# Four-layer graph network: another order of the first layer's work on four engines, its product with the values in two pieces a batch

### Which function is being tuned?

```python
h = jnp.maximum(_layernorm(x, axis=-1), 0.0)
q, k, v = ((h @ W.T + b).reshape(16, 512, 4, 32).transpose(0, 2, 1, 3) for W, b in (Wq_bq, Wk_bk, Wv_bv))
attn = jnp.einsum('bhnd,bhmd->bhnm', q, k) * 32 ** -0.5
attn = jnp.where(adj[:, None, :, :] == 0, -1e9, attn)
attn = jax.nn.softmax(attn, axis=-1)
out = jnp.einsum('bhnm,bhmd->bhnd', attn, v).transpose(0, 2, 1, 3).reshape(16, 512, 128) @ Wo.T + bo
x = x + _layernorm_rsqrt(out) * gamma + beta
```

### What does the change do?

In the product with the values (`weigh`) each half of a batch is one run of 16 products instead of two runs of 8 row-tile/head products with other work between them. The calls in `step` of GpSimd, VectorE, ScalarE and TensorE stand in another order; SyncE's program is as before. On GpSimd the adjacency load stands behind the first normalisation, which stands ahead of most of the second's. On VectorE the moments of b0 open the step, and the mask stands ahead of k's low half. On TensorE the transposes of h and of the last tile of b3 open the step, ahead of the first scores. Nothing is computed differently.

```diff
--- before.py
+++ after.py
@@ -274,8 +274,6 @@
             if b0:
                 if b0.n == 0:
                     load_adj(b0)
-            if b0 and b0.n >= 1:
-                load_adj(b0)
             if b3:
                 pool.wait_ge(s["rtotal_ready"], b3.n + 1)
                 if b3.n >= 1:
@@ -287,9 +285,17 @@
                     pool.wait_ge(s["yg_ready"], b4.n)
                 post.apply_on_pool(nc, pool, yn, lambda t: y[:, t * DIM:(t + 1) * DIM], b4
                                    ).then_inc(s["yn_ready"], 1)
+            if b0:
+                norm.on_pool(nc, pool, b0, s["h_ready"], b0.n)
             if b4:
                 pool.wait_ge(s["yn_ready"], b4.n + 1)
                 nc.gpsimd.tensor_tensor(by_tile(yg[:]), by_tile(yn[:]), gamma, ALU.mult).then_inc(s["yg_ready"], 1)
+            if b0:
+                if b0.n >= 1:
+                    pool.wait_ge(s["hT_psum"], b0.n)
+                norm.apply_on_pool(nc, pool, h, x_tiles(X, b0), b0).then_inc(s["h_ready"], 1)
+            if b0 and b0.n >= 1:
+                load_adj(b0)
             if b4:
                 pool.wait_ge(s["yg_ready"], b4.n + 1)
                 nc.gpsimd.tensor_tensor(by_tile(yb[:]), by_tile(yg[:]), beta, ALU.add).then_inc(s["yb_ready"], 1)
@@ -297,12 +303,6 @@
                 pool.wait_ge(s["yb_ready"], b4.n + 1)
                 nc.gpsimd.tensor_tensor(x_rows(X, b4), x_rows(X, b4), yb[:], ALU.add
                                         ).then_inc(s["x_updated"], 1)
-            if b0:
-                norm.on_pool(nc, pool, b0, s["h_ready"], b0.n)
-            if b0:
-                if b0.n >= 1:
-                    pool.wait_ge(s["hT_psum"], b0.n)
-                norm.apply_on_pool(nc, pool, h, x_tiles(X, b0), b0).then_inc(s["h_ready"], 1)
         return lambda t, stages=None: step(found_at(t, LAGS + 1, stages))
 
     def on_dve(dve):
@@ -369,52 +369,52 @@
 
         def step(found):
             b0, b1, b2, b3 = found
+            if b3 and b3.n < BATCH - 1:
+                reciprocals(b3)
+            if b0:
+                dve.wait_ge(x_got[b0.n % 3], 16 * (b0.n // 3 + 1))
+                norm.moments_of(nc, dve, x_tiles(X, b0), b0)
             masked_scores(b2, 0, 0)
             masked_scores(b2, 0, 1)
             masked_scores(b2, 0, 2)
+            if b0:
+                norm.aggregates(nc, dve, b0)
             masked_scores(b2, 0, 3)
             masked_scores(b2, 1, 0)
-            if b3 and b3.n < BATCH - 1:
-                reciprocals(b3)
             masked_scores(b2, 1, 1)
+            evacuate(b2, 0, 1)
+            if b1:
+                low_half(b1, "q", qhi, qlo, w["bqs"][:, 0:1])
             masked_scores(b2, 1, 2)
-            evacuate(b2, 0, 1)
-            if b1:
-                low_half(b1, "q", qhi, qlo, w["bqs"][:, 0:1])
             masked_scores(b2, 1, 3)
+            masked_scores(b2, 2, 0)
+            if b1:
+                mask(b1)
+            masked_scores(b2, 2, 1)
+            evacuate(b2, 1, 1)
+            if b1:
+                low_half(b1, "k", khi, klo, w["bk"][:, 0:1])
+            masked_scores(b2, 2, 2)
+            masked_scores(b2, 2, 3)
+            masked_scores(b2, 3, 0)
             if b3:
                 divided(b3)
-            masked_scores(b2, 2, 0)
-            masked_scores(b2, 2, 1)
-            evacuate(b2, 1, 1)
-            if b1:
-                low_half(b1, "k", khi, klo, w["bk"][:, 0:1])
-            masked_scores(b2, 2, 2)
-            if b1:
-                mask(b1)
-            if b0:
-                dve.wait_ge(x_got[b0.n % 3], 16 * (b0.n // 3 + 1))
-                norm.moments_of(nc, dve, x_tiles(X, b0), b0)
-            masked_scores(b2, 2, 3)
+            masked_scores(b2, 3, 1)
+            masked_scores(b2, 3, 2)
+            if b1:
+                values(b1)
+            masked_scores(b2, 3, 3)
             evacuate(b2, 2, 1)
-            masked_scores(b2, 3, 0)
-            masked_scores(b2, 3, 1)
-            if b1:
-                values(b1)
-            if b0:
-                norm.aggregates(nc, dve, b0)
-            masked_scores(b2, 3, 2)
-            masked_scores(b2, 3, 3)
             if b3:
                 outputs(b3)
-            evacuate(b2, 3, 1)
             if b3:
                 dve.wait_ge(s["y_ready"], b3.n + 1)
                 post.moments_of(nc, dve, lambda t: y[:, t * DIM:(t + 1) * DIM], b3)
+            evacuate(b2, 3, 1)
+            if b2 and b2.n == BATCH - 1:
+                reciprocals(b2)
             if b3:
                 post.aggregates(nc, dve, b3)
-            if b2 and b2.n == BATCH - 1:
-                reciprocals(b2)
         return lambda t, stages=None: step(found_at(t, LAGS, stages))
 
     def on_act(act):
@@ -460,41 +460,41 @@
 
         def step(found):
             b0, b1, b2, b3 = found
+            if b1:
+                rectify(b1)
             evacuate(b3, 3, 2)
+            evacuate(b3, 3, 3)
             exponentials(b2, 0, 0)
-            evacuate(b3, 3, 3)
             exponentials(b2, 0, 1)
-            if b1:
-                rectify(b1)
             exponentials(b2, 0, 2)
-            evacuate(b2, 0, 0)
             exponentials(b2, 0, 3)
             exponentials(b2, 1, 0)
+            evacuate(b2, 0, 0)
             if b1:
                 high_half(b1, "q", qhi, w["bqs"][:, 0:1])
             exponentials(b2, 1, 1)
             evacuate(b2, 0, 2)
-            exponentials(b2, 1, 2)
+            evacuate(b2, 0, 3)
             if b3:
                 shares(b3)
-            evacuate(b2, 0, 3)
+            exponentials(b2, 1, 2)
             evacuate(b2, 1, 0)
+            exponentials(b2, 1, 3)
             if b1:
                 high_half(b1, "k", khi, w["bk"][:, 0:1])
-            exponentials(b2, 1, 3)
             exponentials(b2, 2, 0)
             evacuate(b2, 1, 2)
             exponentials(b2, 2, 1)
             evacuate(b2, 1, 3)
+            evacuate(b2, 2, 0)
             exponentials(b2, 2, 2)
-            evacuate(b2, 2, 0)
             exponentials(b2, 2, 3)
-            evacuate(b2, 2, 2)
             exponentials(b2, 3, 0)
             exponentials(b2, 3, 1)
+            evacuate(b2, 2, 2)
+            exponentials(b2, 3, 2)
             evacuate(b2, 2, 3)
             evacuate(b2, 3, 0)
-            exponentials(b2, 3, 2)
             exponentials(b2, 3, 3)
         return lambda t, stages=None: step(found_at(t, LAGS, stages))
 
@@ -527,24 +527,22 @@
                                            c["ident"])
             last.then_inc(s["probT_psum"], 1)
 
-        def weigh(b, half, tiles):
+        def weigh(b, half):
             if not b:
                 return
-            if tiles[0] == 0:
-                g = 4 * b.n + 2 * half + 1
-                pe.wait_ge(s["v_ready"], b.n + 1)
-                pe.wait_ge(s["probT_act"], 3 * g + ON_ACT[3])
-                pe.wait_ge(s["probT_dve"], g + 1)
-                if half == 0 and b.n >= 1:
-                    pe.wait_ge(s["oT_ready"], b.n)
-            for mt in tiles:
+            g = 4 * b.n + 2 * half + 1
+            pe.wait_ge(s["v_ready"], b.n + 1)
+            pe.wait_ge(s["probT_act"], 3 * g + ON_ACT[3])
+            pe.wait_ge(s["probT_dve"], g + 1)
+            if half == 0 and b.n >= 1:
+                pe.wait_ge(s["oT_ready"], b.n)
+            for mt in range(TILES):
                 for hd in range(HEADS):
                     last = nc.tensor.matmul(psO[hd * HDIM:(hd + 1) * HDIM, half * 2 * P:(half + 1) * 2 * P],
                                             V[:, b.par, mt * DIM + hd * HDIM:mt * DIM + (hd + 1) * HDIM],
                                             probT[:, half, mt, hd, :], start=(mt == 0), stop=(mt == TILES - 1),
                                             skip_group_check=True)
-            if tiles[-1] == TILES - 1:
-                last.then_inc(s["pv_done"], 1)
+            last.then_inc(s["pv_done"], 1)
 
         def rows_to_columns(b):
             pe.wait_ge(s["h_ready"], b.n + 1)
@@ -571,29 +569,28 @@
 
         def step(found):
             b0, b1, b2, b3 = found
+            if b1:
+                rows_to_columns(b1)
+            transpose_probs(b3, 3, 3)
             for hd in range(HEADS):
                 scores(b2, 0, hd)
-            transpose_probs(b3, 3, 3)
+            if b1:
+                pe.wait_ge(s["hT_ready"], b1.n + 1)
+                nc.tensor.matmul(psW[:], w["wqT"][:], hT[:], start=True, stop=True).then_inc(s["q_psum"], 1)
             scores(b2, 1, 0)
-            if b1:
-                rows_to_columns(b1)
+            weigh(b3, 1)
             transpose_probs(b2, 0, 0)
             scores(b2, 1, 1)
-            weigh(b3, 1, (0, 1))
             scores(b2, 1, 2)
+            transpose_probs(b2, 0, 1)
+            transpose_probs(b2, 0, 2)
             scores(b2, 1, 3)
             scores(b2, 2, 0)
-            if b1:
-                pe.wait_ge(s["hT_ready"], b1.n + 1)
```

(74 more changed lines are left out.)

### What does the profiler show before the change?

The page is one execution under the profiler, slowest core; times in us unless marked ns, Lnnn a source line. Parts: engine busy times, 40 slices in busy tenths (PEclk is TensorE's granted clock), DMA queues, the critical chain, the costliest instruction groups (busy, mean ns, idle before and its releaser), DMA issues.

```text
span 946.0 us, 20886 instructions
## 1 busy us (share of the span) xinstructions
PE 849.9 (90%) x6084; PEld 669.7 (71%) x6084; DVE 793.8 (84%) x2477; ACT 789.3 (83%) x1749; POOL 638.1 (67%) x1012
## 2 busy tenths in 40 slices
PE   3799999999999988489999789999999999868886
PEld 1567666776676766368887678788787887657776
DVE  2678888888888888569998389999999999968994
ACT  1789999999999987679999678888888877599995
POOL 3125555555555545999998958878778786459995
PEclk9999999999999999689999999999999999979999
DMA  9787788888888661253442313131131310001112
GB/s 167 102 112 108 101 113 114 119 114 113 113 114 112 91 89 24 25 75 58 68 59 32 45 23 46 23 45 24 25 45 23 45 24 1 1 1 35 46 36 67
DMA packets 56896, 61.01 MB, mean 64 GB/s; under 512 B 3024, under 2 KB 44112, under 8 KB 56784
## 3 DMA queue, kind: packets, MB, share of 16 engines
q1 hardware_dynamic: 31440, 34.52, 25.2%
q0 software_dynamic: 25344, 25.17, 18.7%
HBM read 55.48 MB, written 4.19 MB: 63 GB/s over the span
## 4 chain that ended last, share of the span: by engine, by line
PE 70%; ACT 12%; issue 8%; DVE 4%; POOL 3%; DMA 2%; SPq 0%; ACTq 0%; POOLq 0%; DVEq 0%
PE gat_psO L1027 10%; PE att_psT L526 9%; PE kinds_psO L1337 6%; PE att_psS L511 6%; PE kinds_psS L1309 6%; PE kinds_psS L1311 5%; PE kinds_psS L1310 5%; PE att_psO L542 5%; PE gat_psT L984 3%; ACT att_prob L437 3%; PE gat_psR L1000 2%; PE gat_psW L1005 2%; ACT gat_leaky L875 2%; PE att_psW L628 2%; PE att_psW L588 2%
## 5 line engine op out<-in xcount | busy, mean ns | idle before, releaser
L437 ACT ACTIVATE att_prob<-att_score,att_low 128x512 f32<-128x512 f32 x256 | 182.6, 715 | 25.7 <-DVE att_low L318 25.7
L1161 DVE COPY_PREDICATED kinds_chosen<-kinds_is_kind,kinds_psS 128x256 f32<-128x256 uint16 x512 | 176.2, 440 | 6.7 <-PE kinds_psS L1311 3.5
L318 DVE CUSTOM_DVE_ANT_0 att_score<-att_psS,att_away 128x512 f32<-128x512 f32 x256 | 165.4, 680 | 17.7 <-PE att_psS L511 12.8
L526 PEld LDWEIGHTS att_psT<-all_kept,att_prob 128*128 128x128 f32 x1024 | 116.0, 142 | 54.5 <-issue 35.2
L526 PE MATMUL att_psT<-all_kept,att_prob 128*128 128x128 f32 x1024 | 148.6, 278 | 4.9 <-ACT att_probT L446 4.1
L446 ACT ACTIVATE att_probT<-att_psT 128x512 f32<-128x512 f32 x192 | 111.2, 589 | 11.9 <-PE att_psT L526 9.7
L1309 PE MATMUL kinds_psS<-kinds_hhi,kinds_ahi 128*128 128x512 f32 x256 | 102.5, 401 | 6.1 <-issue 6.1
L511 PE MATMUL att_psS<-att_ks,att_qs 96*128 96x512 f32 x256 | 96.5, 457 | 11.4 <-DMA att_ks<-att_klo 7.7
L1311 PE MATMUL kinds_psS<-kinds_hhi,kinds_alo 128*128 128x512 f32 x256 | 100.0, 391 | 0.0
L1310 PE MATMUL kinds_psS<-kinds_hlo,kinds_ahi 128*128 128x512 f32 x256 | 99.8, 390 | 0.0
L114 POOL TENSOR_SCALAR att_norm_var<-att_norm_mv 128x4 f32<-128x4 f32 x16 | 3.1, 194 | 139.1 <-DVE att_norm_mv L103 139.1
(11 more groups left out here) (133 smaller groups left out, 2148.2 us busy)
## 6 DMA issues: line engine op xcount, KB each, us to landing
all_adj<-in_adj POOLq DMA_DIRECT2D x48, 512.0 KB, 5.7
att_qs<-att_qhi SPq DMA_DIRECT2D x32, 256.0 KB, 5.0
att_ks<-att_khi SPq DMA_DIRECT2D x32, 256.0 KB, 7.3
all_x<-in_x SPq DMA_DIRECT2D x16, 256.0 KB, 9.2
att_qs<-att_qlo SPq DMA_DIRECT2D x16, 256.0 KB, 7.0
att_ks<-att_klo SPq DMA_DIRECT2D x16, 256.0 KB, 8.7
out<-all_x SPq DMA_DIRECT2D x16, 256.0 KB, 2.3
all_first<-in_first SPq DMA_DIRECT2D x1, 322.5 KB, 3.5
```

Source lines behind the costliest of these rows:

```text
L318: nc.vector.tensor_tensor_reduce(score[:, hd, :], psS[:, hd, :], away[:, b.par, nt * NODES:(nt + 1) * NODES], 1.0, FAR, ALU.add, ALU.min, ...
L437: nc.scalar.activation(prob[:, g % 2, hd, :], score[:, hd, :], ACT.Exp, bias=low[:, g % 2, hd:hd + 1], scale=-1.0, accum_out=total[:, b.pa ...
L526: last = nc.tensor.transpose(psT[:, hd % 2, mt, :], prob[:, g % 2, hd, mt * P:(mt + 1) * P], c["ident"])
L1161: nc.vector.copy_predicated(chosen[:, t % 2, halves[i]], is_kind[:, kind - 1, cols[i]], psS[kind - 1][:, halves[i]]).then_inc(s["score_tak ...
```

### How fast was the old version?

| what | value |
|---|---|
| time, median of 3 runs (lowest to highest) | 948.71 us (947.26 to 950.63) |
| the profiled execution's own time | 947.84 us |
| its span | 946.0 us |
| TensorE (PE) busy | 849.9 us, 90% |
| VectorE (DVE) busy | 793.8 us, 84% |
| ScalarE (ACT) busy | 789.3 us, 83% |
| GpSimd (POOL) busy | 638.1 us, 67% |
| one step of the first layer in the middle of it (first scores at 199.6 and 221.4 us) | about 21.8 us |
| mean busy share of the 16 DMA engines, 120 to 320 us | 0.82 to 0.87 |
| the same, 360 to 400 us | 0.19 |

### What was predicted before the run?

The prediction took a loop through the DMA queue to bound the first layer as much as any engine. About +1.0 us a step over some 14 full steps, +14 us, less about 2 us, gave 961 us, range 942 to 977.

### Faster or slower?

The kernel now needs 2.7% more time.

| | before | after |
|---|---|---|
| median of 6 runs (lowest to highest) | 947.96 us (943.85 to 950.63) | 972.04 us (969.2 to 973.96) |
| the profiled execution's own time, its span | 947.84 us, 946.0 us | 973.95 us, 972.1 us |
| TensorE, VectorE, ScalarE, GpSimd busy | 849.9, 793.8, 789.3, 638.1 us | 843.0, 807.1, 791.2, 641.2 us |
| one step, first scores to first scores, mean of batches 2 to 14 | 21.39 us | 23.28 us |

The new order is slower: after over before is 1.0266, with a 95% interval of 1.0241 to 1.0291. The first scores of batch 2 start at 71.70 us before and at 77.68 us after, those of batch 14 at 328.35 and 357.09 us. So 6.0 us are lost on the way to the full steps, another 22.8 us in twelve full steps (1.9 us each), and about 3 to 5 us come back behind them. Only VectorE's busy time grew noticeably, by 13 us; the rest is waiting.

What follows compares the result with a forecast made beforehand.

Steps and rivals of the forecast that it cites:

- The direction and its cause: First layer, a loop through the DMA queue: slower by over 0.3%, chance 0.64, mainly from the later adjacency load.
- The later landing, put at 1 us: Adjacency load issued about 7 us later, beside k's copies and x: landings 1 us later, within 0 to 1.7 us.
- The 0.34 us of idle ahead of the first scores: TensorE's idle before a step's first scores: transposes of h and the last tile now ahead would hide its 0.34 us.
- The hand-over of k's low part: SyncE's queue: k's low part goes just ahead of x, handed over at 212.87; no change of this hand-over was forecast.
- The wait for x at VectorE's step: b0's moments need x, so masking starts 1.0 us later; ScalarE regains about 0.85 us: near +0.2 us a step.
- The step taken as the base, 21.7 us: Full step before the change, closed by k's low part landing near 221, with q's copies starting 6.6 us in.
- 2 us less at the ends of the layer: Fewer small gaps at the ends of the first layer, taking about 2 us off the total.
- The joined product: Product with the values, pieces joined: saves no work, since the same 64 products run.
- The sum: First layer: about +1.0 us a step over some 14 full steps, +14 us, less about 2 us: 961 us.

### Why was the prediction right in direction and short in size?

**The direction and its cause: right.** The forecast was 961 us within 942 to 977, slower with a chance of 0.64; measured were 972.04 us against 947.96. About half of the loss was foreseen (12 of 24 us), and that half is a balance: the prediction took too much for one part of a step and too little for two others, as told below. The main cause of the outcome is the adjacency load of the first layer, moved behind the normalisation on GpSimd, where it shares the DMA engines with the copies of k and the load of x, which the next step waits for. With that one load put back and all else of the change kept, the kernel took 949.76 us; with that one load made late and nothing else changed, the old order took 979.7 us; with the load left late but cut to a quarter of its bytes for most batches, the changed kernel took 953.48 us. The Trainium skill, in "DMA: Bandwidth & Descriptors", section "Issuing engines are not separate DMA queues", says that transfers started by different engines run on the same 16 DMA engines and interleave. The traces agree: the low part of k, on SyncE's queue, landed in a median of 8.7 us before, 10.2 after, and 8.4 with the load on GpSimd's queue put back.

**The later landing, put at 1 us: too small.** This step failed in size. The prediction took 1 us for the landings, within 0 to 1.7. x did land 1.0 us later (9.2 to 10.2 us), but k's low part landed 1.5 us later (8.7 to 10.2), and over twelve steps the time from its handing-over to the next first scores grew by 1.4 us (8.74 to 10.13). The load moved by 6.0 us within the step, where the prediction took about 7. With only the load moved in the old order this time grew by 2.0 us (8.74 to 10.74), so the price depends on the order around it.

**The 0.34 us of idle ahead of the first scores, taken as hidden by the transposes now ahead of them: wrong.** The transposes stand there, but k's low part lands so much later that TensorE still idled 0.9 us a step ahead of its first scores.

**The hand-over of k's low part: missed.** The prediction took the way from q's copies to k's as unchanged. It grew by 0.7 us (5.64 to 6.31), as ScalarE's new order puts one exponential more ahead of k's high half and VectorE's puts the mask, 1.85 us long, ahead of its low half. With the mask put back behind k's low half, this way fell by 0.3 us, the step by 0.1 us, and the kernel took 971.68 us, as before that edit. So the mask's part of it cost next to nothing; the exponential's part was not tested by itself.

**The wait for x at VectorE's step, 1.0 us late less 0.85 us gained by ScalarE, +0.2 us: right in kind, too high in sum.** VectorE waited 16.4 us for x in nine steps, 1.8 us each, but the masking of scores started only some 0.7 us later than before, 1.2 to 1.55 us behind the first scores instead of 0.6. With x loaded a step earlier and the late adjacency kept, masking started 0.6 us behind them again and the kernel took 966.85 us, 5 us less by the medians (7 by the ratios to before). The way from the first scores to q's copies, which the prediction took to grow by 0.2 us, shrank by 0.2 (7.02 to 6.85) in the changed kernel, and by 0.8 (to 6.18) once x no longer held it up. So the gain is there and about as large as the 0.85 us credited to ScalarE; whether it is ScalarE's early work or TensorE's transposes of h ahead of the scores was not tested.

**The step taken as the base, 21.7 us: unluckily chosen.** It came from the only full step whose scores had waited, 0.34 us; that step took 21.78 us, the mean is 21.39. The terms given for it don't add up either: q's copies start 7.03 us into the step (206.65 less 199.62), not 6.6, and 6.6 with the 14.75 us to the next first scores would be 21.35. Nothing hangs on this, since the forecast adds 1.0 us a step to the measured time.

**2 us less at the ends of the layer: wrong.** Batch 2 starts 6.0 us later after the change (77.68 for 71.70 us), and some of that came back behind the last full step, since batch 14 starts 28.7 us later and the kernel ends 24.1 us later by the medians. Much of the start's loss belongs to the new order itself: with both the adjacency load put back and x loaded earlier, batch 2 still starts 2.8 us later than before the change, and with the adjacency alone put back 4.9 us later, while the old order with the late load starts it 0.7 us later. What in the order does it was not tested.

**The joined product: no saving claimed, and none shown by itself.** No run had it alone. All that is shown is that the whole new order, with the adjacency load put back and x loaded a step earlier, is 0.6 us a step faster than the old one and takes 943.64 us, 0.38% less (0.9962, 0.9947 to 0.9978). How much of that is the joined product, how much the new places of the calls, stays open.

**The sum.** The prediction took 1.0 us a step over 14 steps, less 2 us: 12 us. Measured are 1.9 us a step over twelve full steps, 22.8 us, with 6.0 us more ahead of them and 4.6 us less behind them: 24.1 us by the medians.

### What carries over to other kernels?

When a loop of a pipeline runs through DMA copies, write down for each of its transfers when it is issued, when it lands and who waits, and keep large loads that nobody waits for out of the stretch between the last hand-over and the next use: the same 512 KB, issued some 6 us later in the step and so beside the waited-for copies instead of mostly ahead of them, made 972 us out of 950. In the old order a step had a stretch with the DMA engines idle (a share of 0.00 from 201 to 203 us), and the load was issued in it. A reordering of engines must be judged with the DMA issues held in place; here a useful order (943.64 us) looked like a bad one (972.04 us) for the sake of one load's place and one load's step. And a wait is worth what it delays, not its length: VectorE's wait for x was 1.8 us a step, but it held up the masking by only 0.7, and taking it away gave 0.6 us a step. The waits for x and for k's low part lay in different parts of the loop, so their prices nearly added up: x a step earlier gave 5 to 7 us, the adjacency alone 22, both 28.

### What did the runs show of the hardware?

VectorE's mask, a tensor_scalar on bf16 of 128x2048, took 0.69 us with GpSimd idle and a median of 1.85 us when it started together with GpSimd's product of two SBUF operands (1.28 us by itself). The next product of GpSimd in that stretch took 1.62 instead of 1.28 us, as two rows of the kernel after show:

```profile
249.71 1.85 DVE L361 TENSOR_SCALAR att_away<-all_adj 128x2048 bf16<-128x2048 bf16 x1
251.08 1.62 POOL L304 TENSOR_TENSOR all_x<-all_x,att_yb 128x512 f32<-128x512 f32 x1
```

1.85 is close to the sum of GpSimd's 1.28 and the mask's own 0.69. The Trainium skill, in "SBUF — State Buffer", section "Who interferes with whom", says that VectorE's two-port modes, which tensor_scalar can enter, and GpSimd take turns on a shared port pair, held for a whole instruction. The numbers agree with it. It cost next to nothing here: with the mask moved away from GpSimd's product, and at 0.69 us again, the kernel took 971.68 us.

The kernel before with only the late load was slower (979.7 us) than the changed kernel (972.04 us), though its k landed only 0.3 us later in the median. In it an idle stretch of TensorE of 1.45 us left the granted clock at 2.4 GHz (at 215.50 us), and one of 2.22 us was followed by 1.2 GHz (at 191.30 us). In three other full steps the first scores took 1.16 or 1.17 us after 2.05, 2.21 and 2.17 us of idle (at 263.91, 287.55 and 335.94 us), and in one they took 1.75 us after 1.83 us of idle (at 95.64 us), so the length of the idle stretch alone does not decide it.
